# A selective scan whose odd early tiles are gated on GpSimd, with the log and gate banks exchanged in the even ones

## The edit

In the first twenty tiles, odd and even ones are now treated differently. In an odd tile ScalarE writes the tanh to SBUF (a new buffer in the heads, over the log sums in the large tiles), adds 1 in a second pass (Identity with a bias), and GpSimd multiplies it into the source; VectorE has no gating in them. In an even tile the logarithms go to the bank psG and the gate to psU, each other's place; odd tiles keep the logarithms in psU. The clips of a tile below 20 wait for the decay of one tile earlier than before, those of an odd tile for the gating of the tile ahead as well. The new buffer lies in part where an earlier stage kept rows for a store, so the gate of tile 1 waits for those stores.

```diff
--- before.py
+++ after.py
@@ -682,6 +682,7 @@
         s_hot = m.take(P)
         s_sel = m.two(P)
         s_skipD = m.two(P)
+        s_gate = m.take(B * NH * HEAD)
         s_L = [view(first, i * QUAD * SEG, QUAD * SEG) for i in range(2)]
         at = 2 * QUAD * SEG
         s_carry = view(first, at, NS, NH, CARRY)
@@ -702,11 +703,27 @@
         at += PAIRS
         assert at <= 2 * KT * TI + KT * P + 2 * NH * T
         psA, psG, psU = (psum[:, i * 1024:(i + 1) * 1024] for i in range(3))
+        K_SWAP = 20
+
+        def swapped(x):
+            return isinstance(x.k, int) and x.k < K_SWAP
+
+        def by_pool(x):
+            return swapped(x) and x.k % 2 == 1
+
+        def logs(x):
+            return psG if swapped(x) and not by_pool(x) else psU
+
+        def gates(x):
+            if by_pool(x):
+                return s_gate if isinstance(x, Head) else s_L[x.L]
+            return psU if swapped(x) else psG
         L_BASE, L_ALL, L_LIST = 280, 281, 288
         X_LO, X_HI, X_POS, X_R, X_J, X_JV, X_H, X_T, X_V = range(9)
 
         S = {n: sem(f"scan_{n}") for n in ("clip", "src", "out", "logsum", "inp", "state", "decay", "gate", "ltail",
                                            "htail", "wpad", "ysum", "added", "picked")}
+        s_tanh = sem("scan_tanh")
         rows_in = [sem(f"scan_rows{i}") for i in range(4)]
         first_in = [sem(f"scan_first{g}") for g in range(B // QUAD)]
         packed = [sem(f"scan_packed{g}") for g in range(B // QUAD)]
@@ -980,13 +997,25 @@
                 until(act, "logsum", x.k + 1)
                 until(act, "state", x.k)
                 apart(act)
-                nc.scalar.activation(x.decays(psA), x.decays(psU), ACT.Exp).then_inc(S["decay"], 1)
+                nc.scalar.activation(x.decays(psA), x.decays(logs(x)), ACT.Exp).then_inc(S["decay"], 1)
 
             def gate(x):
                 until(act, "logsum", x.k + 1)
                 until(act, "inp", x.k)
                 apart(act)
-                nc.scalar.activation(x.body(psG), x.body(s_L[x.L]), ACT.Tanh, scale=0.5,
+                if by_pool(x):
+                    if x.k == 1:
+                        for i in range(2):
+                            act.wait_ge(bc_kept[i], 16 * B)
+                            act.wait_ge(head_kept[i], 8 * B)
+                    nc.scalar.activation(x.body(gates(x)), x.body(s_L[x.L]), ACT.Tanh, scale=0.5,
+                                         bias=vec[:, V_LE:V_LE + 1]).then_inc(s_tanh, 1)
+                    act.wait_ge(s_tanh, (x.k + 1) // 2)
+                    nc.scalar.activation(x.body(gates(x)), x.body(gates(x)), ACT.Identity, bias=1.0).then_inc(S["gate"], 1)
+                    return
+                if swapped(x):
+                    until(act, "decay", x.k)
+                nc.scalar.activation(x.body(gates(x)), x.body(s_L[x.L]), ACT.Tanh, scale=0.5,
                                      bias=vec[:, V_LE:V_LE + 1]).then_inc(S["gate"], 1)
 
             def log_tail(x):
@@ -1094,19 +1123,21 @@
 
             def clip(x, mine=None, filled=None):
 
-                until(dve, "decay", x.k)
+                until(dve, "decay", x.k - swapped(x))
+                if by_pool(x):
+                    until(dve, "inp", x.k)
                 if isinstance(x, Pack):
                     dve.wait_ge(s_mine_in, mine)
-                    nc.vector.tensor_copy(x.pads(psU), x.tail(0)).then_inc(S["clip"], 1)
+                    nc.vector.tensor_copy(x.pads(logs(x)), x.tail(0)).then_inc(S["clip"], 1)
                     dve.wait_ge(packed[x.g], filled)
-                    nc.vector.tensor_scalar(x.body(psU), x.part(dt, 0), s_mine[:, 2 * B:2 * B + 1], LOG_FLOOR,
+                    nc.vector.tensor_scalar(x.body(logs(x)), x.part(dt, 0), s_mine[:, 2 * B:2 * B + 1], LOG_FLOOR,
                                             ALU.mult, ALU.max).then_inc(S["clip"], 1)
                     return
                 if isinstance(x, First):
                     until(dve, "ltail", 1)
-                    nc.vector.tensor_copy(x.pads(psU), x.tail(0)).then_inc(S["clip"], 1)
+                    nc.vector.tensor_copy(x.pads(logs(x)), x.tail(0)).then_inc(S["clip"], 1)
                 for h in range(NH):
-                    nc.vector.tensor_scalar(x.log_half(psU, h), x.both(dt)[:, :, h, :], negA[:, h, x.n:x.n + 1],
+                    nc.vector.tensor_scalar(x.log_half(logs(x), h), x.both(dt)[:, :, h, :], negA[:, h, x.n:x.n + 1],
                                             LOG_FLOOR, ALU.mult, ALU.max).then_inc(S["clip"], 1)
 
             def log_sum(x):
@@ -1116,13 +1147,13 @@
                     until(dve, "ltail", x.k - 1)
                 elif isinstance(x.k, int) and x.k < K_FIRST + 2:
                     until(dve, "ltail", NS)
-                nc.vector.tensor_tensor_scan(x.flat(s_L[x.L]), x.flat(s_mask), x.flat(psU), 0.0, ALU.mult,
+                nc.vector.tensor_tensor_scan(x.flat(s_L[x.L]), x.flat(s_mask), x.flat(logs(x)), 0.0, ALU.mult,
                                              ALU.add).then_inc(S["logsum"], 1)
 
             def gated(x):
                 until(dve, "gate", x.k + 1)
                 until(dve, "src", x.k + 1)
-                nc.vector.scalar_tensor_tensor(x.body(s_w[x.w]), x.body(psG), 1.0, x.body(s_w[x.w]), ALU.add,
+                nc.vector.scalar_tensor_tensor(x.body(s_w[x.w]), x.body(gates(x)), 1.0, x.body(s_w[x.w]), ALU.add,
                                                ALU.mult).then_inc(S["inp"], 1)
 
             def state(x, pad=None):
@@ -1213,7 +1244,8 @@
             log_sum(X[0])
             prepare()
             for k in range(K_LOOP):
-                gated(X[k])
+                if not by_pool(X[k]):
+                    gated(X[k])
                 if k + 1 < K_LOOP:
                     clip(X[k + 1], 16, 32)
                     if k + 1 == K_FIRST:
@@ -1261,6 +1293,11 @@
                     x.flat(s_w[x.w]).rearrange("p (b h t) -> p b h t", h=NH, t=HEAD), dtx[:, :, :, 0:HEAD],
                     x.row(s_rowB), ALU.mult).then_inc(S["src"], 1)
 
+            def gated_head(x):
+                until(pool, "gate", x.k + 1)
+                until(pool, "src", x.k + 1)
+                nc.gpsimd.tensor_tensor(x.body(s_w[x.w]), x.body(s_w[x.w]), x.body(gates(x)), ALU.mult).then_inc(S["inp"], 1)
+
             def source_first(x, used):
                 pool.wait_ge(first_in[x.i // 2], 32)
                 until(pool, "ysum", used)
@@ -1325,6 +1362,8 @@
             for k in range(K_LOOP):
                 if k + 1 < K_FIRST:
                     source(k + 1)
+                if by_pool(X[k]):
+                    gated_head(X[k])
                 if k:
                     output(X[k - 1])
                 if K_FIRST <= k + 1 < K_LOOP:
```

## The computation

```python
def _pscan(a, b):
    s = jnp.exp(jnp.cumsum(jnp.log(jnp.clip(a, 1e-06)), axis=1))
    return s * jnp.cumsum(b / (s + 1e-08), axis=1)
...
dt = jax.nn.softplus(bcd[..., 2 * DS:] @ dt_w.T + dt_b)
A = -jnp.exp(A_log)
dA = jnp.exp(dt[..., None] * A)
dB = dt[..., None] * B_s[:, :, None, :]
h = _pscan(dA, dB * x_[..., None])
y = jnp.sum(h * C_s[:, :, None, :], axis=-1) + D_skip * x_
```

## Where the time went without the edit

| what | value |
|---|---|
| median of 3 runs | 671.43 us |
| profiled execution: own time / span | 671.61 us / 669.8 us |
| busy over the span: PE, DVE, ACT, POOL | 71%, 65%, 49%, 50% |
| head tiles, 165 to 225 us, busy: PE, DVE, ACT, POOL | 30.70, 57.84, 23.28, 35.15 us |
| granted TensorE clock in 165 to 225 us | 0.50 |
| log sum of a head tile (L1119) | 1.29 us |
| state scan of a head tile (L1133) | 1.26 us |
| large tiles, 240 to 262 us, busy: DVE, ACT, POOL | 21.28, 6.48, 9.56 us |

### One profiled run, no edit

One profiled execution on the slowest core, in us unless ns is written; L12 is line 12 of the kernel. 1 busy time (PEld: TensorE's weight loads), 2 busy tenths in 40 slices (PEclk: granted clock), 3 DMA queues, 4 the chain that ended last, 5 costly groups with the idle time before them and its releaser, 6 DMA issues.

```text
span 669.8 us, 7386 instructions
## 1 busy us (share of the span) xinstructions
PE 477.4 (71%) x1901; PEld 300.1 (45%) x1902; DVE 433.9 (65%) x1001; ACT 326.9 (49%) x676; POOL 333.7 (50%) x262
## 2 busy tenths in 40 slices
PE   5999999761555436787969997664988776886740
PEld 4676666431222212232346764442655544553630
DVE  0479999998999999998257774667455333333020
ACT  1578899873333324444379996540333222222210
POOL 4323333403666428775223330005778888877875
PEclk9999999985555559898879999555999888889885
DMA  6223443558211124453000001466222332332332
GB/s 191 93 65 97 154 137 126 202 126 240 96 55 70 48 109 137 171 194 133 2 0 1 0 1 31 126 163 272 46 42 46 41 45 45 41 44 46 42 31 24
DMA packets 46705, 59.17 MB, mean 88 GB/s; under 512 B 10806, under 2 KB 39276, under 8 KB 45900
## 3 DMA queue, kind: packets, MB, share of 16 engines
q1 hardware_dynamic: 32304, 39.86, 18.5%
q0 software_dynamic: 12944, 17.93, 13.2%
q10 hardware_dynamic: 1420, 0.96, 0.5%
HBM read 38.25 MB, written 20.47 MB: 88 GB/s over the span
## 4 chain that ended last, share of the span: by engine, by line
POOL 26%; PE 24%; issue 21%; DVE 14%; ACT 11%; DMA 2%; ACTq 1%; DVEq 0%; PEldq 0%; PEld 0%; POOLq 0%
POOL out L1812 12%; POOL work L1802 6%; PE psum L383 4%; DVE work L1133 4%; PE psum L253 3%; POOL work L1267 2%; PE psum L574 2%; DVE xs L1719 2%; PE psum L293 2%; PE psum L564 2%; POOL work L1286 2%; PE psum L1843 2%; PE psum L1853 2%; ACT dt L404 2%; DVE psum L1109 2%
## 5 line engine op out<-in xcount | busy, mean ns | idle before, releaser
L1812 POOL DMA_INDIRECT out<-xs,work x64 | 101.0, 1579 | 22.7 <-issue 18.9
L1802 POOL DMA_INDIRECT work<-x_rows,work x64 | 62.2, 972 | 75.2 <-DVE work L1792 57.9
L1891 ACT ACTIVATE xs<-psum,vec 128x512 f32<-128x512 f32 x64 | 44.0, 688 | 111.8 <-PE psum L1843 110.2
L671 POOL TENSOR_SCALAR xs<-work,convw_s,vec 128x272 f32<-128x272 f32 x32 | 39.3, 1236 | 76.4 <-ACT work L596 76.4
L1843 PE MATMUL psum<-work,dt 128*128 128x512 f32 x128 | 68.6, 667 | 0.8 <-ACT work L1884 0.8
L1789 DVE TENSOR_SCALAR_CACHE_REDUCE work<-psum,first 128x272 f32<-128x272 f32 x64 | 31.9, 499 | 55.9 <-PE psum L1782 55.9
L989 ACT ACTIVATE psum<-first,vec 128x544 f32<-128x544 f32 (+1 forms) x28 | 24.9, 889 | 81.5 <-DVE first L1119 81.5
L915 PE MATMUL psum<-work,ident 128*128 128x272 f32 x64 | 34.9, 701 | 41.1 <-POOL work L1281 41.1
L1853 PE MATMUL psum<-dt,xs 128*128 128x128 f32 x512 | 63.8, 281 | 0.1
L1853 PEld LDWEIGHTS psum<-dt,xs 128*128 128x128 f32 x512 | 61.7, 197 | 1.0 <-issue 0.5
L1906 DVE TENSOR_TENSOR xs<-psum,xn 128x512 f32<-128x512 f32 x16 | 11.1, 692 | 61.3 <-DMA out<-xs,work 55.9
(11 more groups left out here) (262 smaller groups left out, 1116.0 us busy)
## 6 DMA issues: line engine op xcount, KB each, us to landing
first<-patches_in SPq DMA_DIRECT2D x16, 432.0 KB, 2.9
dt_tab<-dt SPq DMA_DIRECT2D x16, 255.0 KB, 3.2
dt_tab<-dtx SPq DMA_DIRECT2D x16, 255.0 KB, 3.4
work<-bc_tab SPq DMA_DIRECT2D x8, 510.0 KB, 6.6
dt<-w_in SPq DMA_DIRECT2D x2, 1792.0 KB, 9.1
h_save<-work SPq DMA_DIRECT2D x1, 2176.0 KB, 6.6
work<-bc_head SPq DMA_DIRECT2D x2, 1088.0 KB, 11.5
work<-h_save SPq DMA_DIRECT2D x1, 2176.0 KB, 8.7
```

The source lines that it names most:

```text
L671: nc.gpsimd.tensor_scalar(both(xs, b)[:, h, :], xpad[s][:, h, 0:T], convw_s[:, h * KC:h * KC + 1], vec[:, V_CB + h:V_CB + h + 1], ALU.mult ...
L1802: pool.indirect_dma_start(gath[u % DEPTH][:, j, :], None, x_rows, bass.IndirectOffsetOnAxis(ap=idx[:, i:i + 1], axis=0)).then_inc(gathered ...
L1812: pool.indirect_dma_start(out, bass.IndirectOffsetOnAxis(ap=idx[:, i:i + 1], axis=0), oute[u % 2][:, j, :], None, compute_op=ALU.add).then ...
L1891: nc.scalar.activation(hid[u % 2][:, f, :], bank[f][:, 0:UNIT], ACT.Gelu, bias=vec[:, V_B1 + u // 2 * FT + f:V_B1 + u // 2 * FT + f + 1]). ...
```

## Expected

VectorE was taken to set the pace in the head tiles; eight gatings off it, 5.6 us, less a small slip a pair, with the large tiles about zero, gave about 5.4 us: 666.0 us, between 662.5 and 670.5.

## On the chip

Change in run time: -0.61%.

The changed kernel took 668.67 us (median of 20 runs, 662.56 to 672.46); the kernel before, run beside it, took 673.36 us (median of 20, 666.40 to 675.61). The ratio is 0.9939, 95% interval 0.9920 to 0.9959: 4.1 us faster, and between 2.8 and 5.4 us by the interval. The profiled execution took 667.67 us, with a span of 665.8 us. Single runs of one kernel scatter by some 1.4% here.

A forecast was written before the change was run, and what follows sets the result against it.

The forecast's parts named there:

- It fits, narrowly: Head tiles: new path from odd log sum to state scan, some 3.1 us, fits under VectorE's 3.3 to 3.4 us.
- The eight equal gatings: Head tiles: eight gatings of 0.70 us leave VectorE, 5.6 us; a small slip a pair leaves 5 to 6 us.
- The large tiles "net about zero": Large tiles: tile 17's 1.19 us gating won, about 1.2 us lost at tile 19 behind the decay; net about zero.

## Afterwards

### Why the prediction was right

The forecast was 5.4 us faster. The ratio gives 4.1 us (2.8 to 5.4) of 673.4 us, so the direction and the mechanism held and the size was somewhat too large. The measured 668.67 us lies 2.7 us above the forecast of 666.0; the kernel before, from whose 671.43 us (three runs) the 666.0 was counted, took 673.36 in the 20 runs. In part the total came out near by luck: of the losses at tiles 15, 17 and 19 (3.4 us in all) the forecast had foreseen only a part, and nothing of what partly made up for them, a wait taken away at tile 19 and time won behind the scan.

- **Main cause.** VectorE was full in the first 16 tiles (57.84 us busy of 60), and each odd tile's gating has left it. The forecast took 0.70 us for each, and up to 0.1 us for even clips that no longer wait behind the decay. Before, 0.80 us lay between the start of a gating and the start of the clips behind it, and a pair of tiles now takes 7.43 us instead of 8.27, which is 5.0 us between tiles 2 and 14, in both traces taken. This needs both halves of the change. With the GpSimd gating alone, and one bank each for logarithms and gates, VectorE waited 1.05 us a pair for a decay that stands behind tanh and Identity, a pair became 0.33 us longer, and the kernel took 678.45 us (ratio 1.0105, 1.0037 to 1.0174). With the exchanged banks alone tile 14 was reached no sooner than before, and the ratio was 0.9982 (0.9940 to 1.0025).
- **"It fits, narrowly": right.** I put the new path from log sum to state scan at 3.1 us against 3.3 to 3.4 us of other VectorE work. In the trace the path took 2.98 us against 3.21, and the product ends 0.23 us ahead of the scan that needs it. Where it often didn't fit was the first odd tile. The first trace of the whole change won 0.82 us there; in its second trace the rows of the third source came late, GpSimd's product stood behind that source in its queue, the scan waited 0.80 us and nothing was won. The kernels changed below tiles 16 and 14 only lost 0.2 us at tile 1 in their traces.
- **The eight equal gatings: wrong by one.** The forecast had eight head gatings won alike. Tile 15's gating was to bring 0.7 us. Tile 15 came 1.27 us later instead. Behind it VectorE counts live rows: it now waits 0.57 us for ScalarE's late copy, and two small instructions took 0.56 and 1.08 us instead of 0.18 and 0.22, ending with the GpSimd products beside them. With the change kept to tiles below 14 they took 0.18 and 0.22 again, and that loss was zero. I had treated GpSimd's new work as free for VectorE as long as its queue kept up.
- **The large tiles "net about zero": wrong.** The forecast set the gating won at tile 17 against a late decay at tile 19. The two tiles lost 2.1 us, in both traces. Tile 17 was to bring the gating's 1.2 us and lost 1.17: TensorE's prefix sum comes behind ScalarE's two passes (a wait of 1.88 us, before 0.80), and a one-element instruction took 2.09 us beside a GpSimd product, before 0.16 (another, of 2.12 us, was as long before). Tile 19 was called right in kind, a late decay eating what the gating gave back, but at 2.09 us of wait against 1.19 us of gating it lost 0.96. With the change kept to tiles below 16 both losses were zero, though a loss of 1.24 us came up at tile 18 in their place (next point).
- **A gain that the forecast didn't have.** In the kernel before, the clips of tile 19 wait for a decay that stands behind TensorE's sums of tile 17. These took 2.36 us in the first trace, with no wait, which is why I saw none; 2.89 us in a second trace, with 0.65 us of wait; and at a granted clock of 0.50, which is the lower level of 1.2 GHz, 3.61 us in the kernel changed below tile 16 only, with 1.37. The exchanged banks take this wait away (3.18 us of sums in the whole change and 3.57 with the exchanged banks alone, and no wait in either). It is worth 0 to 1.2 us by the clock.
- **The sum.** From tile 0 to 25 the changed kernel's traces are 2.36 and 1.50 us ahead of the first trace before, and up to 1.2 us more with the avoided wait: 1.5 to 3.6 us, against 2.8 to 5.4 measured. The two ranges overlap only between 2.8 and 3.6 us. What is left of the difference isn't settled. Steps that vary from run to run hide it: the last tiles of the scan, which follow TensorE's clock (the step from tile 25 to 26 took 7.2 us in two traces with the granted clock at 1.00 there, 8.9 in the first trace of each kernel, and 10.1 in the second trace of the kernel before, at 0.57 and 0.75 in 300 to 310 us), and the start (tile 0's state scan began at 163.40 and 159.92 us in the two traces of the kernel before, at 164.19 and 164.00 in those of the changed one). Between the first traces of the two kernels lie 3.9 us. Of these, 1.6 came before the scan's last state scan started, 2.36 won in the tiles less 0.79 of a later start; 1.7 more came until the stage behind the scan began, with TensorE summing at full clock where before it had partly the lower one. Whether the change shifts those odds, or only met better ones, stays open.

A pair of sums near the scan's end shows that last part. In the timeline of the kernel before, first trace, where the granted clock was 0.66 on average from 320 to 325 us:

```profile
320.02 1.75 PE L942 MATMUL psum<-work 128*128 128x510 f32 x2
```

The same two in the changed kernel's first trace, where it was 1.00 from 315 to 325 us:

```profile
318.45 1.02 PE L959 MATMUL psum<-work 128*128 128x510 f32 x2
```

The page "SBUF — State Buffer" of the Trainium skill has, under "Who interferes with whom", the rule by which tile 15 and tile 17 could have been called: a VectorE instruction with two inputs in SBUF and a GpSimd instruction that reads SBUF shut each other out, as do a VectorE instruction in a two-port mode and any GpSimd one, and the later one "fully blocks". The traces agree: the two-input add of one element took 2.09 us and ended 0.02 us after GpSimd's product (240.02 and 240.00). They also agree that a scan with one SBUF input isn't held up: the log sum, with its other input in PSUM, took 1.29 us in each kernel, although in the changed one GpSimd was busy for 48.00 of 60 us.

### What to carry to other kernels

Work moved to a slack engine pays in steady state when the way round is shorter than what the full engine has left to do, and when no buffer ties the full engine to the longer way; give the second buffer with the move. Then look at every place where the steady state is broken (a count, a list, the last tiles): there each engine's queue is read in order, and the longer passes came back as 1.0 to 1.3 us of lost time at each of three places, in waits and in small VectorE instructions that lasted longer, against 0.83 us won a pair. Here GpSimd's products made small VectorE instructions that read SBUF last 0.56 to 2.09 us instead of 0.16 to 0.22: keep the two apart where the queues allow it.

### What the runs showed of the hardware

- A VectorE instruction of one element a partition (an add, both inputs in SBUF) lasted 2.09 us beside a GpSimd product and 0.16 us without one; the tensor_reduce beside a GpSimd product took 0.69 us, against 0.66 without it.
- Runs of one kernel differ by 1.4% (666.4 to 675.6 us for the kernel before). In the scan, its two traces part only at three steps, by 0.52, 1.71 and 1.13 us, each behind TensorE sums that took longer in the second, where the granted clock rose later or was lower; the other tiles agree to 0.01 us or so. The scan's start differs too (163.40 and 159.92 us). Which of these makes up the 1.4% isn't shown.
- Four TensorE sums of 510 columns in fp32 took 2.36 us where the granted clock rose from 0.50 to 1.00 early in them, and 3.61 us where it stood at 0.50 almost to their end.
